# Last expert of a mixture layer computed in two column halves, with the last weight block loaded as two column halves

## The chip, the cores and the metric

The kernel runs on all 8 cores of one Trainium2 chip. Each core computes one batch element by itself; no data goes from core to core. A core has TensorE (PE, matrix products), VectorE (DVE), ScalarE (ACT), GpSimd (POOL) and SyncE (SP), which here issues the DMAs. The time of a run is that of the slowest core, in microseconds (us); lower is better. Before the change it is 482.2 us, the median of three runs (481.84 to 482.31).

## The reference

Two blocks of a gated cross-attention transformer work on `x` (100 rows of 512 per batch element). Each block adds a tanh-gated cross-attention and a tanh-gated feed-forward layer. The last of these layers is a mixture of eight experts, in which every expert picks 24 of the 100 rows:

```python
affinity = softmax(einsum('bsd,ed->bse', x, gate_w)).transpose(0, 2, 1)
gating, idx = top_k(affinity, k)                       # k = 24 rows for each of 8 experts
x_in = x[bidx, idx]
h = silu(x_in @ w_gate[e].T) * (x_in @ w_up[e].T)      # 512 -> 2048
x_e = h @ w_down[e].T                                  # 2048 -> 512
out = zeros_like(x).at[bidx, idx].add(gating[..., None] * x_e)
x = x + tanh(g_ffn[1]) * out                           # what the kernel stores
```

Everything is float32. The weights of the eight experts are 96 MB and are read by every core.

## The kernel before, in words

The trunk (both attentions, the first feed-forward layer) comes first. The change does not touch it. Its first loads, at 1 to 8 us, are quarters of a projection matrix (128 rows of 2 KB each) and of the context (128 rows of 2.9 KB each). The mixture stage follows.

**Pieces.** The weights of the experts are cut into 96 pieces of 1 MB, each a tile of 128 partitions by 2048 floats, so that one partition's row is 8 KB in memory. Each expert has four pairs of `gate` and `up` pieces and four `down` pieces; a pair `p` covers 512 of the 2048 hidden units. `ORDER` lists all pieces in the order in which they are loaded and used; its last four entries are `down` 28 to 31, the four of the last expert. The pieces go into a ring of 22 slots (`NSLOT`). SP issues them in that order (L1082 to L1084, through the helper at L1380), each after TensorE has released the slot's former piece (`w_used`). All go through one hardware queue.

**Products.** `product` (L1139) waits for a piece and makes four matmuls of 32 stationary by 512 moving columns, one for each quarter of the piece's rows, into four groups of 32 partitions of one PSUM bank; in float32 the trace shows each as two records, so a product is "x8". `gate_or_up` products go to the three banks of `gu`; ScalarE and VectorE copy them out (`gate_leaves`, `up_leaves`). `turn` (L1157) brings them with 16 records of 24 columns into the transposed form, summed over the four groups; `silu` on ScalarE and `hidden` on VectorE make `hT` of it.

**Down and combination.** `down` multiplies `hT` with a `down` piece. The four pieces of an expert add up in one bank, `yb` or `rb` in turn; the last expert uses `rb`. After the fourth, ScalarE copies the bank to `y_parts` (`y_sums`, L1239), and TensorE multiplies that with the scatter matrix (`combine`, L1182), which adds the four partition groups, applies the gating and puts each row in its place. All eight experts add up in the bank `ob`. After the last one VectorE scales `ob` and adds it to `x` (L1308), and SP stores `x` (L1086) and waits for the store. A barrier ends the program.

**Order around the end.** Each engine works through its own list of instructions; they meet at semaphores. On TensorE the last entries are: gate 31, the combination of expert 6, turn 30, up 31, down 28, turn 31, down 29, down 30, down 31, the combination of expert 7.

Of the kernel before, what the change touches and what calls it, by code (L numbers as in the profile page):

```python
# [9 lines left out]
ALU = mybir.AluOpType  # L10
# [6 lines left out]
NQ, D, NK = 100, 512, 722  # L17
# [10 lines left out]
NE = 8  # L28
CAP = NQ // NE * 2
ST = 32  # L30
# [47 lines left out]
class Mem:  # L78
# [14 lines left out]
    def sem(self, name):  # L93
        self.sems.append(self.nc.alloc_semaphore(f"{self.tag}_{name}"))
        return self.sems[-1]
# [943 lines left out]
def mixture_stage(nc, S, A, out):  # L1039

    with ExitStack() as ctx:
# [30 lines left out]
        zeros_done = sem("zeros_done")  # L1072
        norm = Norm(nc, S, 0, sem("var_ready"), sem("std_ready"))

        with nc.Block() as block:

            @block.sync
            def _(sp):
                sp.dma_start(gwT[:].rearrange("p c e -> p (c e)"), A["gate_w"]).then_inc(gw_in, 16)
                for n in range(NSLOT - 3, NSLOT):  # L1080
                    S.load_expert_piece(sp, n)
                for n in range(NSLOT, NPIECES):  # L1082
                    sp.wait_ge(w_used, n - NSLOT + 1)
                    S.load_expert_piece(sp, n)  # L1084
                sp.wait_ge(res_ready, 1)
                sp.dma_start(out, S.X[0:NQ, :]).then_inc(S.out_done, 16)  # L1086
                sp.wait_ge(S.out_done, 16)
# [19 lines left out]
            def _(pe):  # L1107
# [62 lines left out]
                def down(n):  # L1170
                    p = ORDER[n][1]
                    e, k = p // PAIRS, p % PAIRS
                    if k == 0 and e >= 2:
                        pe.wait_ge(y_out, e - 1)
                    pe.wait_ge(h_ready, p + 1)
                    product(n, y_banks[e % 2], lambda t: hT[:, p % HT, t, :], k == 0, k == PAIRS - 1)
                    if k == 0 and 1 <= e < NE - 1:
                        combine(e - 1)

                def combine(e):  # L1180
                    pe.wait_ge(y_out, e + 1)
                    nc.tensor.matmul(ob[0:NQ, :], scatter[:, e, :], y_parts[:, e % 2, :], start=(e == 0), stop=(e == NE - 1)).then_inc(comb_mm, 1)  # L1182
# [20 lines left out]
                combine(NE - 1)  # L1203

            @block.scalar
            def _(act):
# [34 lines left out]
                for n, (matrix, p) in enumerate(ORDER):  # L1241
# [7 lines left out]
                    if matrix == "down" and p % PAIRS == PAIRS - 1:  # L1249
                        y_sums(p // PAIRS)  # L1250

            @block.vector
            def _(dve):
# [46 lines left out]
                for n, (matrix, p) in enumerate(ORDER):  # L1300
# [4 lines left out]
                    if matrix == "down" and p == NPAIRS - LAST_DOWNS:  # L1305
                        hidden(NPAIRS - 1)
                dve.wait_ge(comb_mm, NE)
                nc.vector.scalar_tensor_tensor(out=S.X[0:NQ, :], in0=ob[0:NQ, :], scalar=S.tanh_g[0:NQ, 3:4], in1=S.X[0:NQ, :],  # L1308
                                               op0=ALU.mult, op1=ALU.add).then_inc(res_ready, 1)
# [125 lines left out]
```

## Time and profile before

| what | us |
|---|---|
| median of three runs | 482.2 |
| the profiled execution | 482.32 |
| its span on the slowest core (core 1) | 480.3 |
| outside the span | 2.0 |
| spans of the eight cores | 471.7 to 480.3 |

The profiled execution is one run of the program with the hardware profiler on, and its trace is that of every core. "PEclk" and "granted clock" are the share of TensorE's full 2.4 GHz that the chip granted: 1.00 is 2.4 GHz, 0.50 is 1.2 GHz. A DMA share of 1 means that all 16 DMA engines of the core were busy.

### The profile page before, as it was taken

What the parts mean: (1) busy time and instruction counts of PE and PEld (TensorE: products, weight loads), DVE (VectorE), ACT (ScalarE), POOL (GpSimd) and SP (SyncE); (2) the same over time, 40 slices, a digit from 0 to 9 for tenths busy, and PEclk for the clock granted to TensorE, in tenths of its full rate; (3) what the DMA queues carried; (4) which work ended last, traced back from release to release, by engine and by line L of the source; (5) the groups of instructions that cost most, each with busy time, mean ns of one, the idle gap of its engine ahead of it and who ended that gap; (6) DMA issues with size and microseconds to landing.
All of it is one profiled execution on the core that took longest, in us unless ns stands there. A gap on an engine that the chain in (4) does not pass through costs nothing.

```text
span 480.3 us, 7521 instructions; the slowest of 8 cores (471.7 to 480.3 us)
## 1 busy us (share of the span) xinstructions
PE 399.9 (83%) x3189; PEld 238.5 (50%) x3189; DVE 155.3 (32%) x295; ACT 153.6 (32%) x248; POOL 7.6 (2%) x30
## 2 busy tenths in 40 slices
PE   3979998978797878894699999978979789779793
PEld 3975657756376445772355454434324325324440
DVE  2345587756552994123311111101001010010010
ACT  4383464855652684243121221110101101101110
POOL 1000000000001000002000000000000000000000
PEclk9999799999898655788589999966576576675787
DMA  8696254467499601942499999999999999999991
GB/s 207 232 348 230 89 186 167 151 168 251 159 316 338 249 1 41 316 175 93 172 299 320 353 337 343 349 345 338 319 346 342 339 350 348 343 329 334 342 352 70
DMA packets 19452, 124.67 MB, mean 260 GB/s; under 512 B 3084, under 2 KB 3220, under 8 KB 4700
## 3 DMA queue, kind: packets, MB, share of 16 engines
q1 hardware_dynamic: 19420, 124.20, 76.2%
q8 instruction: 25, 0.41, 0.3%
q14 instruction: 7, 0.06, 0.1%
HBM read 123.99 MB, written 0.20 MB: 259 GB/s over the span
## 4 chain that ended last, share of the span: by engine, by line
DMA 34%; PE 16%; DVE 1%; SPq 1%; ACT 1%; issue 1%
DMA ring<-in_moe_gate 27%; PE moe_gu L1144 7%; DMA ring<-in_moe_down 7%; PE moe_fb L1167 5%; PE moe_rb L1144 1%; SPq L1380 1%; PE moe_yb L1144 1%; PE moe_ob L1182 1%; PE moe_gu L1128 1%; PE moe_yb L1116 0%; PE moe_fb L1136 0%; DVE work L1269 0%; PE moe_rb L1111 0%; ACT KT L1221 0%; DVE best L1268 0%
## 5 line engine op out<-in xcount | busy, mean ns | idle before, releaser
L1144 PE MATMUL moe_gu<-ring,xe 128*32 128x512 f32 x512 | 87.5, 768 | 13.8 <-DMA ring<-in_moe_gate 11.2
L1167 PEld LDWEIGHTS moe_fb<-both,KT 128*128 128x128 f32 x512 | 72.7, 226 | 35.4 <-issue 34.1
L1291 DVE COPY KT<-moe_gu 128x512 f32<-128x512 f32 x32 | 22.1, 692 | 199.9 <-PE moe_gu L1144 199.9
L1167 PE MATMUL moe_fb<-both,KT 128*128 128x24 f32 x512 | 76.0, 300 | 0.5 <-ACT KT L1227 0.5
L1227 ACT COPY KT<-moe_gu 128x512 f32<-128x512 f32 x32 | 18.6, 586 | 114.7 <-PE moe_gu L1144 114.7
L489 PE MATMUL trunk_big<-w,ctxT 128*128 128x512 f32 (+1 forms) x144 | 43.0, 447 | 0.0
L1144 PEld LDWEIGHTS moe_gu<-ring,xe 128*32 128x32 f32 x512 | 13.4, 122 | 48.8 <-issue 47.8
L489 PEld LDWEIGHTS trunk_big<-w,ctxT 128*128 128x128 f32 (+1 forms) x144 | 27.6, 201 | 10.9 <-issue 5.0
L1144 PE MATMUL moe_rb<-ring,hT 128*32 128x512 f32 x128 | 21.8, 759 | 8.7 <-DMA ring<-in_moe_down 7.7
L1144 PE MATMUL moe_yb<-ring,hT 128*32 128x512 f32 x128 | 21.8, 758 | 8.0 <-DMA ring<-in_moe_down 8.0
L1233 ACT ACTIVATE sg<-moe_fb 128x96 f32<-128x96 f32 x32 | 8.0, 250 | 58.6 <-PE moe_fb L1167 58.6
L249 ACT ACTIVATE work<-trunk_big 128x1200 f32<-128x1200 f32 x16 | 18.7, 1170 | 24.0 <-PE trunk_big L241 24.0
L699 ACT ACTIVATE tern<-ring,neg_round 128x2048 fp8e4<-128x2048 f32 x12 | 23.9, 1998 | 6.7 <-DVE ring L849 6.7
L513 PE MATMUL trunk_big<-ctxT,w 128*128 128x362 f32 x96 | 18.2, 356 | 8.1 <-ACT ctxT L665 8.1
L627 PE MATMUL trunk_big<-KT,QM 32*100 32x361 f32 x64 | 19.8, 721 | 2.8 <-ACT work L793 2.0
L513 PEld LDWEIGHTS trunk_big<-ctxT,w 128*128 128x128 f32 x96 | 17.9, 211 | 8.1 <-issue 8.1
L486 PE MATMUL trunk_big<-ctxT,w 128*128 128x362 f32 (+1 forms) x96 | 19.2, 340 | 0.0
L881 DVE TENSOR_REDUCE tops<-trunk_big 100x1 f32<-100x722 f32 x16 | 14.1, 905 | 12.0 <-PE trunk_big L536 11.9
L793 ACT ACTIVATE work<-trunk_big,tops 100x722 f32<-100x722 f32 x16 | 13.6, 855 | 12.3 <-DVE tops L985 12.3
L266 PE MATMUL trunk_big<-work,V 128*32 128x100 f32 (+1 forms) x384 | 12.7, 268 | 4.8 <-ACT work L249 4.6
L486 PEld LDWEIGHTS trunk_big<-ctxT,w 128*128 128x128 f32 x96 | 15.5, 188 | 2.0 <-issue 1.1
L274 DVE RECIPROCAL rden<-trunk_big 128x100 f32<-128x100 f32 x8 | 6.3, 782 | 31.5 <-PE trunk_big L266 31.5
(192 smaller groups left out, 408.5 us busy)
## 6 DMA issues: line engine op xcount, KB each, us to landing
ring<-in_moe_gate SPq DMA_DIRECT2D x32, 1024.0 KB, 31.8
ring<-in_moe_up SPq DMA_DIRECT2D x32, 1024.0 KB, 32.4
ring<-in_moe_down SPq DMA_DIRECT2D x32, 1024.0 KB, 32.1
ring<-in_ffn SPq DMA_DIRECT2D x12, 1024.0 KB, 8.5
ring<-in_kv SPq DMA_DIRECT2D x3, 1024.0 KB, 16.9
ring<-in_wq SPq DMA_DIRECT2D x2, 1024.0 KB, 11.7
ring<-in_wo SPq DMA_DIRECT2D x2, 1024.0 KB, 12.5
ring<-in_ctx SPq DMA_DIRECT2D x4, 361.0 KB, 7.2
```

Source lines behind the costliest of these rows:

```text
L249: self.nc.scalar.activation(self.S.ET[:, n % 2].rearrange("p g t q -> p g (t q)"), self.banks[:, :, 0:CHUNKS * NQ], ACT.Exp).then_inc(self ...
L486: last = nc.tensor.matmul(bank[:, 0:cols.stop - cols.start], w[:, sw, i * D + o * P:i * D + (o + 1) * P], ctxT[:, sc, i, cols], start=star ...
L489: last = nc.tensor.matmul(bank[0:SIZES[g], :], ctxT[:, sc, i, g * P:g * P + SIZES[g]], w[:, sw, i * D:(i + 1) * D], start=start, stop=stop)
L513: last = nc.tensor.matmul(unit_bank(u)[:, 0:cols.stop - cols.start], W[0][:, sw, i * D + o * P:i * D + (o + 1) * P], ctxT[:, sc, i, cols], ...
L627: last = nc.tensor.matmul(head_banks(h)[0:NQ, half, 0:KHALF], S.QM[r:r + DH, c, 0, :], KT1[r:r + DH, c, half * KHALF:(half + 1) * KHALF], ...
L699: nc.scalar.activation(tern[:, n, k, :], piece("f", 4 * n + k), ACT.Sign, bias=S.neg_round[:], saturate=False).then_inc(tern_ready, 1)
L793: nc.scalar.activation(S.junk[0:NQ, n % NE_BUF, :].rearrange("p (s k) -> p s k", s=2), head_banks(n)[0:NQ, :, 0:KHALF], ACT.Exp, bias=S.to ...
L881: nc.vector.tensor_reduce(S.tops[0:NQ, h // HPC, h % HPC, 0:1].unsqueeze(2), bank[0:NQ, :, 0:KHALF], axis=AXY, op=ALU.max, negate=True).th ...
L1144: last = nc.tensor.matmul(bank[t * ST:(t + 1) * ST, :], operand(t), w[:, t * BANK:(t + 1) * BANK], start=start, stop=stop)
L1167: last = nc.tensor.matmul(fb[:, p % 2, at:at + CAP], parts[:, 2 * (p % 2) + k, t * P:(t + 1) * P], both[:], start=True, stop=True)
L1227: nc.scalar.copy(parts[:, 2 * (p % 2), :], gu[:, 2 * p % 3, :]).then_inc(gate_out, 1)
L1291: nc.vector.tensor_copy(parts[:, 2 * (p % 2) + 1, :], gu[:, (2 * p + 1) % 3, :]).then_inc(up_out, 1)
```

## The change

Only the last expert and the end of the program are changed.

- The fourth `down` piece of the last expert (piece 95) is loaded by two DMAs in place of one: output columns 0 to 255, then 256 to 511, of each of its four quarters. Each moves 512 KB in rows of 1 KB, 512 rows, and has its own semaphore. Both wait for the same release as the one DMA did.
- The four `down` products of the last expert are made as two halves of 256 moving columns (`last_expert_down`): half 0 into `rb`, half 1 into bank 1 of `gu`. For piece 95 each half waits for its own DMA.
- ScalarE copies half 0 of the sum, VectorE half 1, where ScalarE copied all 512 columns.
- The combination of the last expert is two matmuls of 256 columns into the two banks of `fb`. `ob` now holds experts 0 to 6 only, and VectorE adds it to `x` as soon as that is complete. Then it adds each half of the last expert, and SP stores each half of `x` (100 rows of 1 KB) after its own addition.

```diff
+        HALF = D // 2
+        last_banks = [y_banks[(NE - 1) % 2], gu[:, 1, :]]
...
-                for n in range(NSLOT, NPIECES):
+                for n in range(NSLOT, NPIECES - 1):
                     sp.wait_ge(w_used, n - NSLOT + 1)
                     S.load_expert_piece(sp, n)
-                sp.wait_ge(res_ready, 1)
-                sp.dma_start(out, S.X[0:NQ, :]).then_inc(S.out_done, 16)
-                sp.wait_ge(S.out_done, 16)
+                sp.wait_ge(w_used, NPIECES - NSLOT)
+                for k in range(2):
+                    columns = slice(k * HALF, (k + 1) * HALF)
+                    sp.dma_start(S.expert_place(NPIECES - 1).rearrange("p (t d) -> p t d", t=4)[:, :, columns],
+                                 A["moe_down"][NE - 1, PAIRS - 1].rearrange("p (t d) -> p t d", t=4)[:, :, columns]).then_inc(last_half_in[k], 16)
+                for k in range(2):
+                    sp.wait_ge(res_ready, k + 1)
+                    sp.dma_start(out[:, k * HALF:(k + 1) * HALF], S.X[0:NQ, k * HALF:(k + 1) * HALF]).then_inc(S.out_done, 16)
+                sp.wait_ge(S.out_done, 32)
...
+                def last_expert_down(n, p, k):
+
+                    if k < PAIRS - 1:
+                        pe.wait_ge(*S.expert_piece_in(n))
+                    if k == 0:
+                        pe.wait_ge(up_out, NPAIRS - 1)
+                    for half in range(2):
+                        if k == PAIRS - 1:
+                            pe.wait_ge(last_half_in[half], 16)
+                        w = S.expert_place(n)
+                        for t in range(4):
+                            last = nc.tensor.matmul(last_banks[half][t * ST:(t + 1) * ST, 0:HALF], hT[:, p % HT, t, :], w[:, t * D + half * HALF:t * D + (half + 1) * HALF],
+                                                    start=k == 0, stop=k == PAIRS - 1)
+                        if k == PAIRS - 1:
+                            last.then_inc(last_mm, 1)
+                    if k < PAIRS - 1:
+                        last.then_inc(w_used, 1)
...
-                combine(NE - 1)
+                pe.wait_ge(h_ready, NPAIRS)
+                for half in range(2):
+                    pe.wait_ge(last_y, half + 1)
+                    nc.tensor.matmul(fb[0:NQ, half, 0:HALF], scatter[:, NE - 1, :], y_parts[:, (NE - 1) % 2, half * HALF:(half + 1) * HALF],
+                                     start=True, stop=True).then_inc(last_comb, 1)
...
+                act.wait_ge(comb_mm, NE - 2)
+                act.wait_ge(last_mm, 1)
+                nc.scalar.copy(y_parts[:, (NE - 1) % 2, 0:HALF], last_banks[0][:, 0:HALF]).then_inc(last_y, 1)
...
-                dve.wait_ge(comb_mm, NE)
+                dve.wait_ge(comb_mm, NE - 1)
                 nc.vector.scalar_tensor_tensor(out=S.X[0:NQ, :], in0=ob[0:NQ, :], scalar=S.tanh_g[0:NQ, 3:4], in1=S.X[0:NQ, :],
-                                               op0=ALU.mult, op1=ALU.add).then_inc(res_ready, 1)
+                                               op0=ALU.mult, op1=ALU.add).then_inc(sum_added, 1)
+                dve.wait_ge(last_mm, 2)
+                dve.wait_ge(last_y, 1)
+                nc.vector.tensor_copy(y_parts[:, (NE - 1) % 2, HALF:D], last_banks[1][:, 0:HALF]).then_inc(last_y, 1)
+                dve.wait_ge(sum_added, 1)
+                for half in range(2):
+                    dve.wait_ge(last_comb, half + 1)
+                    columns = slice(half * HALF, (half + 1) * HALF)
+                    nc.vector.scalar_tensor_tensor(out=S.X[0:NQ, columns], in0=fb[0:NQ, half, 0:HALF], scalar=S.tanh_g[0:NQ, 3:4], in1=S.X[0:NQ, columns],
+                                                   op0=ALU.mult, op1=ALU.add).then_inc(res_ready, 1)
```

TensorE at the end of the program before. The names after `ring` are slots of pieces, `moe_rb` and `moe_gu` are PSUM banks, `moe_ob` is the bank of the sum over experts:

```order
L1144 MATMUL moe_gu<-ring_76,xe 32x512 x4
L1144 MATMUL moe_rb<-ring_77,hT 32x512 x4
L1167 MATMUL moe_fb<-both,KT_56 128x24 x8
L1144 MATMUL moe_rb<-ring_78,hT 32x512 x4
L1144 MATMUL moe_rb<-ring_62,hT 32x512 x4
L1144 MATMUL moe_rb<-ring_61,hT 32x512 x4
L1182 MATMUL moe_ob<-V_57,KT_56 100x512
```

The same place in the changed kernel, whose line numbers are later ones:

```order
L1153 MATMUL moe_gu<-ring_76,xe 32x512 x4
L1203 MATMUL moe_rb<-ring_77,hT 32x256 x4
L1203 MATMUL moe_gu<-ring_77,hT 32x256 x4
L1176 MATMUL moe_fb<-both,KT_56 128x24 x8
L1203 MATMUL moe_rb<-ring_78,hT 32x256 x4
L1203 MATMUL moe_gu<-ring_78,hT 32x256 x4
L1203 MATMUL moe_rb<-ring_62,hT 32x256 x4
L1203 MATMUL moe_gu<-ring_62,hT 32x256 x4
L1203 MATMUL moe_rb<-ring_61,hT 32x256 x4
L1203 MATMUL moe_gu<-ring_61,hT 32x256 x4
L1236 MATMUL moe_fb<-V_57,KT_56 100x256 x2
```

Each of the four down products has become two of half the columns, into `rb` and `gu`, and the one combination has become two; nothing else on TensorE has another place.

VectorE at the end, before and then changed (`KT_56` holds the copies out of `gu`, `V_57` is `y_parts`):

```order
L1291 COPY KT_56<-moe_gu 128x512
L1297 TENSOR_TENSOR hT<-sg,moe_fb 128x4x24
L1291 COPY KT_56<-moe_gu 128x512
L1297 TENSOR_TENSOR hT<-sg,moe_fb 128x4x24 x2
L1308 SCALAR_TENSOR_TENSOR x<-moe_ob,tanh_g,x 100x512
```

```order
L1328 COPY KT_56<-moe_gu 128x512
L1334 TENSOR_TENSOR hT<-sg,moe_fb 128x4x24 x2
L1345 SCALAR_TENSOR_TENSOR x<-moe_ob,tanh_g,x 100x512
L1349 COPY V_57<-moe_gu 128x256
L1354 SCALAR_TENSOR_TENSOR x<-moe_fb,tanh_g,x 100x256 x2
```

The addition of 512 columns keeps its place behind the last `hidden` but now waits for expert 6 only; behind it stand the copy of half 1 and the two half additions.

## Rows read from the trace of the kernel before

**Rows 1.** The page's first section: span, busy time of each engine.
```profile
span 480.3 us, 7521 instructions; the slowest of 8 cores (471.7 to 480.3 us)
PE 399.9 (83%) x3189; PEld 238.5 (50%) x3189; DVE 155.3 (32%) x295; ACT 153.6 (32%) x248; POOL 7.6 (2%) x30
```

**Rows 2.** Spans and mean granted clocks of two other cores.
```profile
core 0: 479.1 us, clock 0.818
core 2: 477.9 us, clock 0.817
```

**Rows 3.** Chain that ended last, core 1, last 50 us: start, length, what.
```profile
439.46 31.98 DMA ring<-in_moe_down
471.44 0.14 issue
471.58 1.10 PE moe_rb L1144 x8
...
472.70 0.59 ACT V L1239
...
473.34 2.01 PE moe_ob L1182 x2
...
475.38 0.75 DVE x L1308
```

**Rows 4.** Timeline, core 1: start, length, engine, line, operation, [idle before <-releaser].
```profile
429.96 12.78 SPq L1380 DMA_DIRECT2D ring<-in_moe_down  x4
...
459.66 1.13 PE L1182 MATMUL moe_ob<-V,KT 128*100 128x512 f32 x2
...
463.55 0.69 DVE L1291 COPY KT<-moe_gu 128x512 f32<-128x512 f32 x1 [4.61 <-PE moe_gu L1144]
...
467.12 0.25 ACT L1233 ACTIVATE sg<-moe_fb 128x96 f32<-128x96 f32 x1 [4.35 <-PE moe_fb L1167]
467.40 0.26 DVE L1297 TENSOR_TENSOR hT<-sg,moe_fb 128x96 f32<-128x96 f32 x1 [3.00 <-ACT sg L1233]
...
471.58 1.06 PE L1144 MATMUL moe_rb<-ring,hT 128*32 128x512 f32 x8 [1.40 <-DMA ring<-in_moe_down]
...
476.15 0.33 SPq L1086 DMA_DIRECT2D out<-x  x1
```

**Rows 5.** Core 1 by stretches: busy times, then granted clock, DMA share, GB/s.
```profile
4.00:8.00 4.00, 0.00 (x0) 0.00 (x0) 0.69 (x1) 1.41 (x2) 0.00 (x0) 1.00 0.97 305
436.00:466.00 30.00, 25.46 (x147) 12.42 (x146) 3.41 (x8) 3.34 (x8) 0.00 (x0) 0.72 0.99 339
466.00:469.50 3.50, 2.47 (x22) 1.32 (x25) 0.26 (x1) 0.25 (x1) 0.00 (x0) 1.00 1.00 419
...
472.70:473.30 0.60, 0.00 (x0) 0.00 (x0) 0.00 (x0) 0.58 (x1) 0.00 (x0) 1.00 0.00 0
473.30:475.40 2.10, 2.00 (x2) 0.38 (x2) 0.02 (x1) 0.00 (x0) 0.00 (x0) 0.52 0.00 0
477.00:478.00 1.00, 0.00 (x0) 0.00 (x0) 0.00 (x0) 0.00 (x0) 0.00 (x0) 0.50 0.59 170
```

**Rows 6.** Timeline of core 0, its last product, combination and store.
```profile
469.55 1.93 PE L1144 MATMUL moe_rb<-ring,hT 128*32 128x512 f32 x8 [1.41 <-DMA ring<-in_moe_down]
472.18 2.03 PE L1182 MATMUL moe_ob<-V,KT 128*100 128x512 f32 x2 [0.70 <-ACT V L1239]
475.03 0.33 SPq L1086 DMA_DIRECT2D out<-x  x1
```

**Rows 7.** Timeline of core 2, the same place.
```profile
466.55 4.59 PE L1144 MATMUL moe_rb<-ring,hT 128*32 128x512 f32 x24
471.87 1.10 PE L1182 MATMUL moe_ob<-V,KT 128*100 128x512 f32 x2 [0.72 <-ACT V L1239]
473.79 0.33 SPq L1086 DMA_DIRECT2D out<-x  x1
```

**Rows 8.** SP's longest waits, core 1: who waited for whom, total us, times, longest.
```profile
SPq L1075 <- DMA out<-x: 2.2, 1, 2.2
```

More of the change, by code:

```diff
@@ L1072, in mixture_stage @@
         zeros_done = sem("zeros_done")
+        last_half_in, last_mm, last_y, last_comb, sum_added = [sem(f"last_half_in{k}") for k in range(2)], sem("last_mm"), sem("last_y"), sem("last_comb"), sem("sum_added")
+        HALF = D // 2
+        last_banks = [y_banks[(NE - 1) % 2], gu[:, 1, :]]
         norm = Norm(nc, S, 0, sem("var_ready"), sem("std_ready"))
@@ L1175, in down @@
                     pe.wait_ge(h_ready, p + 1)
+                    if e == NE - 1:
+                        last_expert_down(n, p, k)
+                        return
                     product(n, y_banks[e % 2], lambda t: hT[:, p % HT, t, :], k == 0, k == PAIRS - 1)
-                    if k == 0 and 1 <= e < NE - 1:
+                    if k == 0 and 1 <= e:
                         combine(e - 1)
+                def last_expert_down(n, p, k):
[14 more added lines that the diff above has]
+                        last.then_inc(w_used, 1)
                 def combine(e):
                     pe.wait_ge(y_out, e + 1)
-                    nc.tensor.matmul(ob[0:NQ, :], scatter[:, e, :], y_parts[:, e % 2, :], start=(e == 0), stop=(e == NE - 1)).then_inc(comb_mm, 1)
+                    nc.tensor.matmul(ob[0:NQ, :], scatter[:, e, :], y_parts[:, e % 2, :], start=(e == 0), stop=(e == NE - 2)).then_inc(comb_mm, 1)
                 pe.wait_ge(xe_low, 1)
@@ L1248, in _ @@
                         silu(NPAIRS - 1)
-                    if matrix == "down" and p % PAIRS == PAIRS - 1:
+                    if matrix == "down" and p % PAIRS == PAIRS - 1 and p < NPAIRS - 1:
                         y_sums(p // PAIRS)
+                act.wait_ge(comb_mm, NE - 2)
+                act.wait_ge(last_mm, 1)
+                nc.scalar.copy(y_parts[:, (NE - 1) % 2, 0:HALF], last_banks[0][:, 0:HALF]).then_inc(last_y, 1)
             @block.vector
```

## The prediction

> **What bounds the kernel now.** I read the page first. TensorE is busy for 83% of the span [rows 1], but that is a mean over stages and says nothing of the end, where the whole change lies. The chain that ended last does [rows 3]: on core 1, the slowest of the eight [rows 2], its last 41 us are one DMA of a down piece followed by a string of single steps. The stretches [rows 5] say that the DMA engines work at a share of 0.99 from 436 to 466 us, at 339 GB/s, so in this stage the arrival of weights sets the pace; in the last 3.5 us of loading the rate is 419 GB/s. What follows the last arrival has nothing beside it. From the landing at 471.44 to the issue of the store at 476.15 are 4.71 us: issue 0.14, product 1.10, gap 0.02, ScalarE copy 0.59, gap 0.04, combination 2.01, gap 0.02, addition 0.75, and 0.02 to the store [rows 3, 4]. From there to the end of the span are 4.15 us (480.3 - 476.15). The profiled execution took 482.32 us, 2.0 outside its span; that is 0.1 above the median of 482.2, and I count from it.
>
> The clock matters in this string. On core 1 the granted clock is 1.00 (2.4 GHz) during the copy and 0.52 in the stretch of the combination [rows 5]: it falls to 1.2 GHz at about 473.3 us, after TensorE stood idle on both sides of a single product. Core 0 ran both its last product (1.93) and its combination (2.03) slowly, and took 5.62 from the landing (469.41, which is 0.14 ahead of the product) to the store at 475.03; core 2 ran the combination in 1.10 [rows 6, 7]. So the product is 1.06 or 1.93 and the combination 1.10 or 2.02. The difference of the two levels is the streaming part at the high one: 0.87 of the product, 0.92 of the combination, with 0.19 and 0.18 fixed. Halves of 256 columns are then 0.62 or 1.06 for the product (0.44 or 0.87 of streaming, 0.19 fixed) and 0.64 or 1.10 for the combination.
>
> **The change, part by part.**
>
> *The half columns on VectorE and ScalarE.* A VectorE operation out of PSUM takes 0.69 for 512 columns and 0.26 for 96 [rows 4], which is 1.03 ns a column; the 0.75 addition becomes 0.75 - 0.26 = 0.49, and the copy 0.69 - 0.26 = 0.43. ScalarE: 0.59 and 0.25 give 0.38.
>
> *The string after the second half of piece 95 has landed.* Issue 0.14; product of half 1, 0.62; gap 0.02; then TensorE need not wait for any copy of half 1, because the combination of half 0 stands first. Its copy by ScalarE follows the product of half 0. The first half lands about 1.2 us earlier (half of 1 MB at 419 GB/s), so product 0.62 and copy 0.38 fit ahead of the second landing. During that combination VectorE copies half 1 (0.43 against 0.64), so the second combination follows directly, and the first addition runs beside it. Two combinations back to back cost 1.10 if the second's weight load is hidden and 1.28 if not: I take 1.2, or 2.1 at the low clock. Last: gap 0.02, addition of half 1 in 0.49, 0.02 to the store. Sum: 0.14 + 0.62 + 0.02 + T + 0.02 + 0.49 + 0.02 = 1.31 + T.
>
> *The clock in it.* With the same landing the combinations would run from about 472.2 to 473.4, where core 1 still had the high level. Whether it lasts, given the later landing below, I can't read off; I take the first high and the second low, T = 0.64 + 1.0 = 1.64, and keep 1.2 and 2.1 as ends. The string is 2.95 in place of 4.71: 1.76 gained, between 1.3 and 2.2.
>
> *The load in rows of 1 KB.* Piece 95 goes as 1024 rows of 1 KB in place of 128 of 8 KB, 64 rows on each DMA engine. No row of this kind is in the trace. The nearest loads are those of 4 to 8 us, in rows of 2 and 2.9 KB: 305 GB/s at a share of 0.97, which is 8% under the 339 at 0.99 of the 8 KB rows [rows 5]. Counted as a cost of each row, 2.4 KB at 19.7 GB/s an engine takes 122 ns and at 21.4 GB/s 112 ns: 10 ns a row, or 0.6 us for 64 rows less 8. The start of the program has other reasons to be slow, so the lower bound is nothing. I take 0.4. The far end is the store: 200 KB in rows of 2 KB went at 170 GB/s with a share of 0.59 [rows 5], 288 GB/s at full share, 114 ns a row against 78 at 419 GB/s. Its excess of 36 ns would make 64 rows 2.3 us longer; a full 114 ns for each 1 KB row would make them 64 x 0.114 = 7.3 in place of 2.5, so 4.8 longer.
> The Trainium skill, Advanced Engine Details and Errata, section Clock Domains, gives 42 to 43 ns for an unobstructed 1 KiB descriptor; by it the 64 rows are 2.7 us, 0.2 over the 2.5 of now. No row here shows such a transfer.
>
> *Its issue.* The last four issues took 12.78 us, about 3.2 each, and ended at 442.7 [rows 4], while the store's took 0.33: the queue is full and takes a piece as one leaves. An issue that ends 28.7 us ahead of its landing has some nine pieces ahead of it. If room is counted in rows, two halves of 512 rows need that of eight pieces, and the last half is taken in with about two pieces still ahead, 5 us or so. The queue doesn't run dry, and SP has nothing else to issue then. Nothing, then; if the estimate is out by two pieces, it is up to 1 us, which the range covers.
>
> *More and smaller instructions ahead.* Down 28 to 30 also go in halves. If the fixed 0.19 isn't hidden between the halves, each is that much longer. On cores 0 and 1 TensorE waits 1.4 us for piece 95 [rows 4, 6], which covers it. On core 2 it doesn't wait at all: 24 records in 4.59 us [rows 7], so there up to 0.6 is added, against 0.89 saved behind the product (2.65 from 471.14 to 473.79, now 1.2 + 0.02 + 0.49 + 0.02 = 1.73, almost all of it the wait for the copy). Core 2 ends 2.4 earlier than core 1 [rows 2] and doesn't matter.
>
> *The early addition.* `ob` is complete with the combination at 459.66 [rows 4]; VectorE takes it behind the last `hidden` (467.66), 0.75 to 468.4, three microseconds ahead of its next work. It costs nothing; if it had to stand behind the landing it would be 0.75.
>
> *The store.* At 170 GB/s its 200 KB take 1.2 us of the 4.15 [rows 5]. Half the bytes in half-length rows: 0.6 saved if rows cost by their bytes, nothing if by their number, and 0.3 lost if the first store is still draining when the second comes, which is 0.5 to 1.1 us after it. I take 0.3 saved.
>
> **Sum.** Core 1: 4.71 - 2.95 = 1.76, less 0.4 for the load, plus 0.3 for the store: 1.7 us. Core 0 at the low clock: 5.62 against 0.14 + 1.06 + 0.02 + 2.1 + 0.53 = 3.85, so 1.8 - 0.4 + 0.3 = 1.7, and with a span of 479.1 [rows 2] it stays below core 1. 482.32 - 1.7 = **480.6**.
>
> **Rivals.**
> *The halves don't stream like one piece.* The second half pays a time of its own between the transfers, or the 36 ns excess of the store's rows, or the clock is low in the whole string. For it: a DMA of small rows has never been in this place. Against it: full pieces, each 32 us from issue to landing [rows 3], go through at 339 and 419 GB/s, 3.1 and 2.5 us each [rows 5], so fixed costs overlap. With the store as measure (0.33 of issue and a wait of 2.2 [rows 4, 8], of which the bytes are 1.2), some 1.2 us would be fixed; the gain is 1.7 + 0.4 - 1.2 = 0.9, with the low clock 0.4. Time 481.3 to 482.6, centre 481.8.
> The Trainium skill, DMA: Bandwidth & Descriptors, section Bandwidth, says to batch DMAs to 1 MiB or more for three quarters of the peak; by that rule two of 512 KB are worse than one, and this rival is what it would look like here.
> *Rows bound by their number (slower).* Piece 95 takes 114 ns for each of the 64 rows of an engine: landing 4.8 later, gain elsewhere 1.8 + 0.3, result 482.32 + 2.7 = 485.0. It turns slower than before from 70 ns a row (2.0 us more). For it: the store's rows. Against: those are writes to HBM on 10 engines, and the reads at 4 to 8 us show 122 ns for 2.4 KB, nearly all of it bytes.
> *More than forecast.* The high clock holds for both combinations, the rows cost nothing and the store saves 0.6: 2.2 + 0.6 = 2.8 at most, time 479.5 to 480.0.
> *The change doesn't help the slowest core.* Another core with a later arrival or a bound TensorE sets the end; by core 2 the gain is still 0.9 + 0.3 less up to 0.6, and cores vary by more than that. Time about 481.7, counted with the first rival.
>
> **How the numbers follow.** A measurement of this kernel tells 0.2% (1.0 us, so below 481.2 or above 483.2) from no change. Forecast, 480.0 to 481.2: 0.50. More than forecast: 0.10. First rival and the other core: 0.27, nearly all within 0.2%. Slower rival: 0.13. So faster 0.60, same 0.27, slower 0.13. The range: up to 482.5 it takes in the first rival, down to 479.5 the larger gain; only the slower rival and the tails are left out.
>
> **What would show it.** In the changed profile, the gap from the landing of the second half to the second store should be near 3.0 us, with no wait of TensorE for ScalarE or VectorE between the last product and the second combination. The two halves should land 1.2 to 1.5 us apart, and the last stretch of loading should move near 400 GB/s at full share; if it moves 250 or less, rows are dear and the forecast fails. The first addition should end before 470. The forecast would also be wrong if the last issue reached into the last 5 us before the landing, or if the end came from a core whose TensorE is never idle.

## The result, and the profile after

| | before | changed |
|---|---|---|
| median of 22 runs each, taken in turn (us) | 482.93 | 480.63 |
| ratio | 1 | 0.9957, 95% interval 0.9937 to 0.9978 |
| profiled execution (us) | 482.32 | 481.79 |
| its span on the slowest core (us) | 480.3 | 479.1 |

The ratios here and below leave out the executions in which one die was slow at a low granted clock; the medians include them. The ratio is a gain of 2.1 us, between 1.1 and 3.0; 1.7 was forecast. A second series of the same kernel (a2, below) gave 0.998 (0.995 to 1.001), a gain of 1.0. With the six series of its variants (e1, e2, e2b, e6, e6b, e9) these are eight ratios of kernels with the split string, 0.9956 to 0.9997 with a mean of 0.9973, which is 1.3 us: the 2.1 stands at the upper side of them. Single executions of one kernel differ by more than the effect (the changed one from 478.1 to 485.0), since the slowest of eight cores is a different one in each. What the change does is therefore read from the strings of single cores, which at one clock level repeat to a few hundredths of a microsecond, and only its size from the times.

The spans of the changed kernel and of two of its cores (span, mean granted clock):

```profile
span 479.1 us, 7598 instructions; the slowest of 8 cores (472.3 to 479.1 us)
core 1: 477.9 us, clock 0.831
core 3: 479.1 us, clock 0.825
```

Core 1 of the changed kernel, the last 7 us, answers to [rows 3, 4]: start, length, engine, line, operation, idle time before and its releaser.

```profile
469.05 0.64 PE L1203 MATMUL moe_rb<-ring,hT 128*32 128x256 f32 x8 [1.78 <-DMA ring<-in_moe_down]
469.48 0.64 PE L1203 MATMUL moe_gu<-ring,hT 128*32 128x256 f32 x8
470.55 0.64 PE L1203 MATMUL moe_rb<-ring,hT 128*32 128x256 f32 x8 [0.44 <-DMA ring<-in_moe_down]
471.31 0.37 ACT L1287 COPY V<-moe_rb 128x256 f32<-128x256 f32 x1 [4.75 <-PE moe_rb L1203]
471.85 0.64 PE L1203 MATMUL moe_gu<-ring,hT 128*32 128x256 f32 x8 [0.66 <-DMA ring<-in_moe_down]
472.42 1.29 PE L1236 MATMUL moe_fb<-V,KT 128*100 128x256 f32 x4
472.56 0.42 DVE L1349 COPY V<-moe_gu 128x256 f32<-128x256 f32 x1 [5.06 <-PE moe_gu L1203]
473.21 1.03 DVE L1354 SCALAR_TENSOR_TENSOR x<-moe_fb,tanh_g,x 100x256 f32<-100x256 f32 x2 [0.22 <-PE moe_fb L1236]
473.72 0.85 SPq L1095 DMA_DIRECT2D out<-x  x2
```

Both halves of piece 95 have their own wait (0.44 and 0.66). The combinations (x4) start at 472.42, inside the tail of the last product: TensorE waits for no copy. The copies of 0.37 and 0.42 lie beside TensorE's work. The second addition ends at 474.24 and the second store is issued then (the x2 ends at 474.57, one issue takes 0.33). From the start of the last product to that issue are 2.39 us, where core 1 took 4.57 before (471.58 to 476.15 in [rows 4]) and core 5, at the high clock throughout, 3.68. Core 5 before:

```profile
467.58 1.07 PE L1144 MATMUL moe_rb<-ring,hT 128*32 128x512 f32 x8 [1.41 <-DMA ring<-in_moe_down]
469.34 1.10 PE L1182 MATMUL moe_ob<-V,KT 128*100 128x512 f32 x2 [0.70 <-ACT V L1239]
471.26 0.33 SPq L1086 DMA_DIRECT2D out<-x  x1
```

Core 3 of the changed kernel, which set its span, is at the low clock:

```profile
469.05 1.08 PE L1203 MATMUL moe_rb<-ring,hT 128*32 128x256 f32 x8 [1.43 <-DMA ring<-in_moe_down]
469.88 1.11 PE L1203 MATMUL moe_gu<-ring,hT 128*32 128x256 f32 x8
470.73 1.11 PE L1203 MATMUL moe_rb<-ring,hT 128*32 128x256 f32 x8
471.81 1.08 PE L1203 MATMUL moe_gu<-ring,hT 128*32 128x256 f32 x8
472.82 2.03 PE L1236 MATMUL moe_fb<-V,KT 128*100 128x256 f32 x4
...
474.88 0.48 DVE L1354 SCALAR_TENSOR_TENSOR x<-moe_fb,tanh_g,x 100x256 f32<-100x256 f32 x1 [0.30 <-PE moe_fb L1236]
```

Here products take 1.08 and the combinations 2.03. TensorE waits 1.43 us for piece 94 and then works without a pause, so the last product is not held up by its load. From the last product to the last issue are 3.55 us (471.81 to 475.36, where the second addition ends), against 5.48 on cores at the low clock before ([rows 6]: 469.55 to 475.03).

The end of the loading on core 1, before (landing at 471.44) and changed (471.71): busy times, granted clock, DMA share, GB/s.

```profile
465.00:470.00 5.00, 3.97 (x36) 2.20 (x32) 0.26 (x1) 0.25 (x1) 0.00 (x0) 1.00 0.92 377
470.00:471.50 1.50, 0.18 (x4) 0.00 (x0) 0.00 (x0) 0.00 (x0) 0.00 (x0) 1.00 0.09 38
```

```profile
466.00:470.50 4.50, 2.34 (x35) 1.08 (x34) 0.92 (x2) 0.25 (x1) 0.00 (x0) 1.00 0.92 302
470.50:471.80 1.30, 0.64 (x8) 0.19 (x8) 0.00 (x0) 0.37 (x1) 0.00 (x0) 1.00 0.14 46
```

At the same DMA share of 0.92 the stretch brings 302 GB/s where 377 came before; how much of that is the short rows, these rows alone don't tell. In both kernels the DMA engines move next to nothing in the last 1.2 to 1.4 us before the landing.

### The profile page after: what moved, and what is told of

Read it like the earlier page. It is cut to its first block, busy times and chain, and to the rows that moved or that the text cites. A ratio compares the mean times of both kernels' runs of the same rounds, so it can differ in the third digit from the quotient of the medians.

```text
span 479.1 us, 7598 instructions; the slowest of 8 cores (472.3 to 479.1 us)
## 1 busy us (share of the span) xinstructions
PE 395.0 (82%) x3223; PEld 238.4 (50%) x3223; DVE 156.8 (33%) x298; ACT 153.6 (32%) x248; POOL 7.6 (2%) x30
## 4 chain that ended last, share of the span: by engine, by line
DMA 34%; PE 16%; DVE 1%; ACT 1%; issue 1%; SPq 0%
DMA ring<-in_moe_gate 27%; DMA ring<-in_moe_down 7%; PE moe_gu L1153 6%; PE moe_fb L1176 5%; PE moe_yb L1153 1%; PE moe_rb L1153 1%; PE moe_gu L1137 1%; SPq L1426 0%; PE moe_ob L1212 0%; PE moe_fb L1236 0%; PE moe_rb L1203 0%; PE moe_gu L1203 0%; PE moe_yb L1125 0%; PE moe_fb L1145 0%; DVE work L1306 0%
## 5 line engine op out<-in xcount | busy, mean ns | idle before, releaser
L1153 PE MATMUL moe_gu<-ring,xe 128*32 128x512 f32 x512 | 82.0, 720 | 17.9 <-DMA ring<-in_moe_gate 16.8
L1176 PEld LDWEIGHTS moe_fb<-both,KT 128*128 128x128 f32 x512 | 70.8, 221 | 32.3 <-issue 30.3
L1176 PE MATMUL moe_fb<-both,KT 128*128 128x24 f32 x512 | 73.9, 295 | 0.5 <-ACT KT L1261 0.5
L489 PE MATMUL trunk_big<-w,ctxT 128*128 128x512 f32 (+1 forms) x144 | 40.7, 428 | 0.1
L489 PEld LDWEIGHTS trunk_big<-w,ctxT 128*128 128x128 f32 (+1 forms) x144 | 26.1, 190 | 10.1 <-issue 4.5
L1153 PE MATMUL moe_rb<-ring,hT 128*32 128x512 f32 x96 | 17.9, 826 | 5.8 <-DMA ring<-in_moe_down 5.8
```

What stands on the lines that cost most here:

```text
L489: last = nc.tensor.matmul(bank[0:SIZES[g], :], ctxT[:, sc, i, g * P:g * P + SIZES[g]], w[:, sw, i * D:(i + 1) * D], start=start, stop=stop)
L1153: last = nc.tensor.matmul(bank[t * ST:(t + 1) * ST, :], operand(t), w[:, t * BANK:(t + 1) * BANK], start=start, stop=stop)
L1176: last = nc.tensor.matmul(fb[:, p % 2, at:at + CAP], parts[:, 2 * (p % 2) + k, t * P:(t + 1) * P], both[:], start=True, stop=True)
```

## The experiments

"String" below is the time from the start of the last product (of its second half, where it has halves) to the issue of the last store, on cores where TensorE waits for the load. "Spacing" is from the start of the product of piece 94 to that of the last of piece 95, on such cores; it is the time that piece 95 takes to arrive. Before: spacing 2.47 (2.46 to 2.48 on six cores), string 3.68 at the high clock and 5.48 at the low one, and 4.1 us from the issue of the store to the end of the span. Changed: spacing 2.70 to 2.83 on five cores and 3.29 on a sixth, string 2.39 and 3.55, and 3.66 (3.63 to 3.74) from the last issue to the end. With halves, a store has been issued when the addition ahead of it ends.

**One load (e1).** Piece 95 comes in one DMA; products, copies and stores in halves as in the changed kernel.

```diff
-                for n in range(NSLOT, NPIECES - 1):
+                for n in range(NSLOT, NPIECES):
...
-                        if k == PAIRS - 1:
-                            pe.wait_ge(last_half_in[half], 16)
```

> The changed kernel, but piece 95 comes in one DMA of 8 KB rows. Theory A (the time is the string after the last landing; small rows cost about 0.3 us of landing): the piece lands about 2.5 us after piece 94 in place of 2.7 to 2.8, but the products of both halves then stand behind the landing, 0.44 us more at the high clock, 0.85 at the low one. From landing to the last store about 3.0 us on cores at the high clock in place of 2.5; the time is 0.2 us above the changed kernel, which can't be told from it. Theory B (the small rows cost a microsecond or more, hidden by a lucky run): piece 95 lands a microsecond earlier than in the changed kernel and the time falls below it, under 0.994 of before.

Ratio 0.9966 (0.9941 to 0.9992). Core 3 of it (low clock):

```profile
466.92 1.08 PE L1195 MATMUL moe_rb<-ring,hT 128*32 128x256 f32 x8 [0.69 <-DMA ring<-in_moe_down]
...
469.39 1.08 PE L1195 MATMUL moe_rb<-ring,hT 128*32 128x256 f32 x8 [0.55 <-DMA ring<-in_moe_down]
470.22 1.11 PE L1195 MATMUL moe_gu<-ring,hT 128*32 128x256 f32 x8
471.26 2.03 PE L1228 MATMUL moe_fb<-V,KT 128*100 128x256 f32 x4
```

The piece arrives 2.47 after piece 94, as before (2.44 to 2.49 on four more cores). Its two half products stand one behind the other, 0.83 for the first. So the split load wins 0.83 at the low clock and pays 0.3 or more for it: a small part of the gain. At the high clock half products start 0.43 apart (469.05 and 469.48 above), and 0.43 is what it wins there; no waiting core of e1 was at the high clock, so the 3.0 of theory A was not seen. The time agrees with theory A and is not under 0.994, as B wanted.

**Two loads alone (e3).** The kernel before, with piece 95 in two DMAs of 256 columns and a product that waits for both.

```diff
-                for n in range(NSLOT, NPIECES):
+                for n in range(NSLOT, NPIECES - 1):
...
+                for k in range(2):
+                    columns = slice(k * D // 2, (k + 1) * D // 2)
+                    sp.dma_start(...[:, :, columns], ...[:, :, columns]).then_inc(last_part_in[k], 16)
```

> The kernel before, with the one edit that piece 95 comes as two DMAs of 256 columns (1 KB rows); the product waits for both. Theory A: it lands 0.25 to 0.35 us later than one DMA would, 2.7 to 2.8 us after piece 94, and nothing is gained: 1.0005 to 1.001 of before. Theory B (the split itself shortens the load, or the gain is a shift of the whole DMA stream): it lands no later and the time is under 0.998 of before.

Ratio 1.0013 (0.9992 to 1.0034). Core 1 of it:

```profile
466.91 1.06 PE L1154 MATMUL moe_rb<-ring,hT 128*32 128x512 f32 x8 [1.14 <-DMA ring<-in_moe_down]
469.69 1.07 PE L1154 MATMUL moe_rb<-ring,hT 128*32 128x512 f32 x8 [1.72 <-DMA ring<-in_moe_down]
```

The spacing is 2.78, and 2.75 to 2.82 on three more cores: 0.3 us for 56 more rows on each DMA engine, 5.4 ns a row. A fifth core has 3.29, as one core of the changed kernel had. In the seven profiles with two DMAs of 1 KB rows for piece 95 alone (the changed kernel, a2, e2, e2b, e3, e5, e6), 37 cores wait for both pieces: 25 have 2.67 to 2.85, the other 12 have 3.04 to 3.76, and the mean is 2.93. One DMA of 8 KB rows took 2.44 to 2.49 on all eleven such cores (six before, five in e1). Two DMAs with short rows thus cost 0.3 on two cores of three, 0.6 to 1.3 on the third, and 0.46 in the mean. That the slow ones shared their HBM with a core still loading would fit e4, below, but no run tests it. The longest, core 4 of e2:

```profile
462.63 0.64 PE L1202 MATMUL moe_rb<-ring,hT 128*32 128x256 f32 x8 [1.07 <-DMA ring<-in_moe_down]
466.39 1.08 PE L1202 MATMUL moe_gu<-ring,hT 128*32 128x256 f32 x8 [0.23 <-DMA ring<-in_moe_down]
```

Theory A in size on four cores of five; the ratio can't tell 1.0006 from 1.

**Half products alone (e5).** As e3, with the product of piece 95 in two halves into one bank, each after its DMA; one copy, one combination, one store.

```diff
+                        for half in range(2):
+                            pe.wait_ge(last_part_in[half], 16)
+                            for t in range(4):
+                                last = nc.tensor.matmul(bank[t * ST:(t + 1) * ST, half * (D // 2):(half + 1) * (D // 2)], operand(t), ...)
```

> The kernel before, with piece 95 in two DMAs and its product in two halves of 256 columns into the same bank, each after its own DMA; one copy, one combination, one store as before. Theory A: of the string only the product shrinks, from 1.06 to 0.64 behind the landing (1.95 to 1.10 at the low clock), less 0.3 for the load: 0.1 to 0.5 us, 0.999 to 1.000 of before. Most of the change's gain then lies in the copy that TensorE no longer waits for (0.6), the half addition (0.25) and the store (0.4). Theory B (the overlap of load and product is the gain): 0.996 of before.

Ratio 0.9982 (0.9958 to 1.0006), which takes in theory A and theory B. Core 1 of it:

```profile
463.55 1.07 PE L1158 MATMUL moe_rb<-ring,hT 128*32 128x512 f32 x8 [0.85 <-DMA ring<-in_moe_down]
466.77 0.64 PE L1152 MATMUL moe_rb<-ring,hT 128*32 128x256 f32 x8 [0.67 <-DMA ring<-in_moe_down]
...
470.04 0.34 SPq L1092 DMA_DIRECT2D out<-x  x1
```

The string is 3.27 on three cores at the high clock, 0.41 less than 3.68, as theory A says. The changed kernel's 2.39 is 0.88 less again: that is what the split of copy, combination and addition brings (forecast for it: 0.65 of copy and gaps, 0.26 of addition, less 0.1 for the second weight load, 0.81).

**One store (e2, e2b).** The changed kernel with `x` stored by one DMA after both additions, twice, the second time beside the changed kernel itself (a2).

```diff
-                for k in range(2):
-                    sp.wait_ge(res_ready, k + 1)
-                    sp.dma_start(out[:, k * HALF:(k + 1) * HALF], S.X[0:NQ, k * HALF:(k + 1) * HALF]).then_inc(S.out_done, 16)
+                sp.wait_ge(res_ready, 2)
+                sp.dma_start(out, S.X[0:NQ, :]).then_inc(S.out_done, 16)
```

> The changed kernel, but x is stored by one DMA of 2 KB rows after both halves. Theory A (the second store is only 50 KB when the end waits for it): from the issue of the store to the end of the span 4.1 us as before, in place of about 3.7 counted from the second issue; 0.4 to 0.5 us slower than the changed kernel, 0.9965 of before. Theory B (the store's time is latency, not bytes): 3.7 us or the same time as the changed kernel.

> One store of x in the changed kernel, a second time, beside the changed kernel itself. Theory A (the store is worth its 0.46 us of trace and no more): 0.001 above the changed kernel of this call, 0.9965 of before or so; the 0.9997 of the first time was spread. Theory B (two stores matter by more than the trace of the end shows): again within 0.999 to 1.001 of before and 0.003 or more above the changed kernel.

> The changed kernel as it is, beside the runs of this call. Both theories: 0.994 to 0.998 of before; of the cores whose TensorE waits for the last half, the string from the start of the last half product to the issue of the last store is 2.4 us at the high clock and 3.55 at the low one.

Ratios: e2 0.9997 (0.9967 to 1.0026), e2b 0.9956 (0.9930 to 0.9982), a2 0.9980 (0.9950 to 1.0010). Core 1 of e2 issues its one store at 471.65, and its span is 475.8:

```profile
469.24 0.64 PE L1202 MATMUL moe_gu<-ring,hT 128*32 128x256 f32 x8 [0.68 <-DMA ring<-in_moe_down]
...
470.59 1.03 DVE L1353 SCALAR_TENSOR_TENSOR x<-moe_fb,tanh_g,x 100x256 f32<-100x256 f32 x2 [0.22 <-PE moe_fb L1235]
471.65 0.34 SPq L1094 DMA_DIRECT2D out<-x  x1
```

From the issue to the end are 4.06 to 4.23 us on all sixteen cores of the two kernels, against 3.52 to 3.74 with two stores (a2 and the changed kernel). So the second store is worth 0.46 us in the trace. The times don't show it: with one store the ratio was once above and once below that of the changed kernel. Theory B of the first run is out by the trace, that of the second by e2b, and the size stays unconfirmed by a time.

**Short rows everywhere (e4).** The kernel before, with all 32 down pieces in two DMAs of 256 columns.

```diff
+            for k in range(2):
+                columns = slice(k * D // 2, (k + 1) * D // 2)
+                sp.dma_start(expert_place(n).rearrange("p (t d) -> p t d", t=4)[:, :, columns],
+                             src.rearrange("p (t d) -> p t d", t=4)[:, :, columns]).then_inc(done, 16)
```

> The kernel before, with each of the 32 down pieces loaded as two DMAs of 256 columns (1 KB rows), on the same semaphore; products, copies and stores as before. Theory A (a row costs 5 ns of its DMA engine, which shows only where the engine and not HBM is the limit): down pieces in the middle of the stage land as before, at 339 GB/s for both cores of a pair, only the last four are 0.3 us later each; 0.5 to 1.5 us slower, 1.001 to 1.003. Theory B (each row costs its 5 ns everywhere): 32 times 0.3 us, 9.6 us slower, 1.02. Theory C (512 rows at a time fill the queue, so that less is in flight): a loss of more than 1 us with gaps in the DMA share of the middle of the stage.

Ratio 1.0339 (1.0313 to 1.0366), 16.4 us or 0.51 for each piece: more than any of the three theories said. Core 1 from 300 to 440 us (busy times, granted clock, DMA share, GB/s), before and then this kernel:

```profile
300.00:440.00 140.00, 117.20 (x652) 53.44 (x648) 13.73 (x33) 15.71 (x36) 0.00 (x0) 0.69 1.00 340
```

```profile
300.00:440.00 140.00, 111.04 (x573) 49.00 (x569) 11.93 (x28) 13.54 (x32) 0.00 (x0) 0.66 1.00 318
```

The DMA share stays 1.00, so there are no gaps (C, as it was put, is out), and the rate falls from 340 to 318. Theory A, by which a row's cost hides behind the shared HBM, is out too. B is right in kind, but under full load of all cores the loss is nearly twice what it is at the end: 0.51 us for 56 rows is 9 ns each. One thing more changed: less was in flight. From issue to landing of a `gate` piece went from 31.8 to 17.7 us (operation, count, size, median us), and no run tells how much of the loss is this and how much the rows:

```profile
ring<-in_moe_gate SPq DMA_DIRECT2D x32, 1024.0 KB, 31.8
```

```profile
ring<-in_moe_gate SPq DMA_DIRECT2D x32, 1024.0 KB, 17.7
```

**Four loads (e7), and the same count of DMAs with long rows (e8, e9).** e7 is e3 with four DMAs of 128 columns. e8 is e4 with each down piece cut by partitions, 64 rows of 8 KB in each DMA. e9 lays piece 95 out half after half, so that each half has rows of 4 KB; it stands on e6, below.

e8, against the kernel before:

```diff
+            for k in range(2):
+                sp.dma_start(expert_place(n)[k * P // 2:(k + 1) * P // 2, :], src[k * P // 2:(k + 1) * P // 2, :]).then_inc(done, 16)
```

e9, against e6 (the place of the halves in the weights as stored is changed to match):

```diff
-                    columns = slice(k * HALF, (k + 1) * HALF)
...
+                    columns = slice(k * PIECE // 2, (k + 1) * PIECE // 2)
+                    sp.dma_start(S.expert_place(NPIECES - 1)[:, columns], A["moe_down"][NE - 1, PAIRS - 1, :, columns]).then_inc(last_half_in[k], 16)
...
+                            at = t * D + half * HALF if k < PAIRS - 1 else (4 * half + t) * HALF
```

> The kernel before, with piece 95 as four DMAs of 128 columns (512-byte rows, 128 on each DMA engine), the product waiting for all. From piece 94 to 95 the kernel before takes 2.47 us, two DMAs with 1 KB rows 2.78. Theory A (time per row, 5.5 ns at this place): 120 rows more than 8 are 0.66 us, 3.1 us apart. Theory B (a fixed 0.15 us for each DMA in the queue): 2.47 + 4 x 0.15 = 3.1 as well if each DMA pays, but 0.3 if only the cut pays: 2.8. Read from cores whose TensorE waits for the piece.

> The kernel before, with each of the 32 down pieces loaded as two DMAs, but cut by partitions: 64 rows of 8 KB each, so that the number of DMAs and their size are those of the kernel with halved columns and the rows are not short. Theory A (a short row costs some 10 ns of its DMA engine): 0.999 to 1.001 of before, 340 GB/s in the middle of the stage, 32 us from issue to landing. Theory B (it is the smaller DMA, or the emptier queue behind it): 1.02 to 1.034, about 320 GB/s.

> The kernel with the extra matmuls behind down 29 and 30, and piece 95 stored half after half in memory and on chip, so that each of its two DMAs has 128 rows of 4 KB in place of 512 of 1 KB. Theory A (rows cost, not the cut): the last half lands 2.5 us after piece 94 in place of 2.75, all else as in the kernel with the extra matmuls; 0.993 to 0.997 of before. Theory B (the cut costs): 2.75 us again and the same time.

e7, core 2: the last two products start 3.28 apart, 3.26 and 3.32 on two more cores; 120 more rows of an engine cost 0.81, 6.8 ns each, somewhat more than forecast. Of theory B the 2.8 is out; a fixed cost for each DMA is settled by e9. e7 was run once, for its trace. (Two other cores had 3.68 and 4.38; why is not known.)

```profile
465.94 1.93 PE L1154 MATMUL moe_rb<-ring,hT 128*32 128x512 f32 x8 [1.53 <-DMA ring<-in_moe_down]
469.22 1.94 PE L1154 MATMUL moe_rb<-ring,hT 128*32 128x512 f32 x8 [1.34 <-DMA ring<-in_moe_down]
```

e8 was meant as the control and is none: ratio 1.2068 (1.2000 to 1.2137), so each of the 32 cut pieces cost some 3.1 us more, about as much as a piece takes. Two stretches of its core 1; which piece was arriving in them the rows don't say:

```profile
343.50:345.50 2.00, 2.00 (x10) 0.34 (x5) 0.00 (x0) 0.16 (x1) 0.00 (x0) 0.50 0.96 320
346.00:354.00 8.00, 4.69 (x23) 2.94 (x23) 0.85 (x2) 0.25 (x1) 0.00 (x0) 0.50 1.02 214
```

With all DMA engines busy the rate falls to 214 GB/s in the second, where the kernel before holds 340. Loads into 64 partitions each are slow for a reason that was not looked for, and e8 says nothing on short rows.

e9 does. Core 4 of it:

```profile
467.38 0.64 PE L1208 MATMUL moe_rb<-ring,hT 128*32 128x256 f32 x8 [1.92 <-DMA ring<-in_moe_down]
...
468.24 1.07 PE L1194 MATMUL moe_gu<-ring,xe 128*32 128x512 f32 x8
469.10 0.64 PE L1208 MATMUL moe_rb<-ring,hT 128*32 128x256 f32 x8
469.80 0.64 PE L1208 MATMUL moe_gu<-ring,hT 128*32 128x256 f32 x8
```

The spacing is 2.42 here and 2.45 or 2.46 on three more cores, as with one DMA, where the same kernel with 1 KB rows (e6) has 2.68 to 2.85 on seven cores and 3.45 on the eighth. So on these four cores the cut into two DMAs costs nothing, and the usual 0.3 is that of the short rows. Two more cores of e9 had 2.80 and 3.41: the larger losses come with 4 KB rows too, and what they are stays open. The ratio of e9 is 0.9971 (0.9939 to 1.0002), which a gain of 0.3 us could not show in.

**Extra matmuls in the waits (e6, e6b).** The changed kernel with one product more behind down 29 and down 30, into a bank that nobody reads.

```diff
+                def filler(n):
+                    w = S.expert_place(n)
+                    for t in range(4):
+                        nc.tensor.matmul(gu[t * ST:(t + 1) * ST, 2, :], xe[:, t, NE - 1, :], w[:, t * BANK:(t + 1) * BANK], start=True, stop=True)
...
+                    if k in (1, 2):
+                        filler(n)
```

> The changed kernel, with four extra matmuls of 512 columns (0.9 us at the high clock) behind down 29 and behind down 30, whose result nobody reads: they fill the wait of TensorE for the next piece. Theory A (the clock falls because TensorE idles between the last pieces): the last half product takes 0.64 and the combinations 1.29 on nearly all cores, 0.3 to 1 us faster than the changed kernel where a core at the low clock was the slowest one, 0.994 of before. Theory B (the low clock of the end comes from the stage before, and cores that are behind are bound by TensorE): the fillers delay these cores by 1.7 us each pair at the low clock, and the time is 0.5 to 2 us above the changed kernel.

> The kernel with the extra matmuls behind down 29 and 30 once more, beside the half-major one. All eight cores again at the high clock in the last products and combinations (0.64 and 1.29), which it would be by chance in few runs; 0.995 to 0.998 of before.

All eight cores of e6 have 0.64 for the last half product and 1.29 for the combinations; so has e9, with 1.11 on one core. Without the extra matmuls 9 of the 32 cores of the changed kernel, a2, e2 and e2b took 1.5 or more for the combinations. Core 6 of e6, the slowest of its profile:

```profile
472.15 1.07 PE L1195 MATMUL moe_gu<-ring,xe 128*32 128x512 f32 x8
473.01 0.64 PE L1208 MATMUL moe_rb<-ring,hT 128*32 128x256 f32 x8
473.97 0.64 PE L1208 MATMUL moe_gu<-ring,hT 128*32 128x256 f32 x8 [0.32 <-DMA ring<-in_moe_down]
474.54 1.29 PE L1243 MATMUL moe_fb<-V,KT 128*100 128x256 f32 x4
```

None of 16 cores fell where 9 of 32 did, which is hardly chance: TensorE's idle time between the last pieces lets the clock fall. (A core can also be at the low clock before these waits, as core 4 of the changed kernel was.) Theory A's clock is right; of theory B, a loss of 2 us is out, one of 0.5 is not. The ratios are 0.9972 (0.9943 to 1.0001) and, beside e9, 0.9985 (0.9955 to 1.0015): not better than the changed kernel by anything that can be measured. No version is shown to beat it. The trace of e6b is not used here.

## Why the prediction was right, and where its terms were off

- **Where the gain comes from: as forecast.** The wait for a copy between last product and combination is gone, the product and the addition behind the landing are halves. At the high clock the string went from 3.68 to 2.39, at the low one from 5.48 to 3.55; e5 and e1 divide it as the sum did. The halves landed 1.30 apart on core 1 (1.2 to 1.5 was the sign) and the first addition ended at 467.5 (before 470).
- **The pieces of the string** met their values: half product 0.64 or 1.08 (0.62, 1.06), copies 0.37 and 0.42 (0.38, 0.43), half addition 0.48 (0.49), both combinations 1.29 or 2.03 (1.2, 2.1). From landing to last issue, with 0.14 of issue, 2.53 at the high clock, where 1.31 + 1.2 = 2.51 was worked out.
- **The clock** was the step that missed for core 1. The forecast took one combination at each level, 2.95. No waiting core of the changed kernel showed that mix: both were high or both low, 2.53 or 3.69. Core 1 had it high and gained 2.2 in this term where 1.76 stood. e6 shows what decides: with the waits filled, no core fell.
- **The load** was 0.4 and measured 0.46 in the mean: 0.3 on 25 of 37 cores, 0.6 to 1.3 on 12. The lower bound of nothing is out by e3. The far end, 114 ns for each row taken from the store, is out as well, and with it the slower rival: a piece of 64 rows on an engine takes 2.77 us on most cores, 43 ns a row, and the longest of all, 3.76 us, is 59 ns a row, under the 70 from which the rival turned slower. The Trainium skill, Advanced Engine Details and Errata, section Clock Domains, has 42 to 43 ns for an unobstructed 1 KiB descriptor; on most cores the trace agrees. The 10 ns a row that was read from the start of the program is near what e4 showed for a loaded chip (9 ns); on most cores the last piece paid 5.4.
- **The rate of the last stretch** was a sign that did not come out: near 400 GB/s at full share was asked for, and 302 at a share of 0.92 was measured. It stayed above the 250 at which the forecast was to fail. The 419 GB/s that the prediction calls the rate of the last 3.5 us of loading is that of a stretch which ends 1.9 us before the landing; from 470.00 on the rate is 38. The 1.2 us worked out from 419 came out at 1.30 all the same.
- **The first rival** was the halves that don't stream. On four cores of six e9 shows halves with 4 KB rows arriving in the time of one piece, so no DMA pays a time of its own there. The Trainium skill's rule to batch to 1 MiB (DMA: Bandwidth & Descriptors, section Bandwidth) did not bind on these four: two of 512 KB behind each other in a full queue took 2.42 to 2.46 us, as one of 1 MB. For the third of the cores that lose 0.6 to 1.3 the rival is not out: e9 has such a core too, with long rows, and the eleven cores with a single DMA have none.
- **The store** was 0.3 and measured 0.46 in the trace: nearer to the 0.6 by bytes than to nothing by rows.
- **The smaller instructions ahead** were put at up to 0.6 for a core that TensorE holds up. They cost nothing that shows: at the high clock the second half product starts 0.43 after the first (469.05 and 469.48 on core 1), and the extra product of 512 columns in e6 takes twice that, 0.86 (472.15 to 473.01). For core 2 the prediction has 0.89 saved where its own numbers give 2.65 - 1.73 = 0.92; nothing hangs on it.
- **The queue** was off by much, without cost. SP was to take in the last half about 5 us ahead of its landing. On core 1 the two issues took 13.06 us from 439.33, so they ended 19.3 us ahead of the landing at 471.7. A half took 6.5 us to issue and a whole piece 3.3, where four times the rows should have taken four times as long: room in the queue doesn't go by the number of rows alone (start and length of three whole pieces' issues, then of the two halves'):

```profile
429.38 9.90 SPq L1426 DMA_DIRECT2D ring<-in_moe_down  x3
439.33 13.06 SPq L1091 DMA_DIRECT2D ring<-in_moe_down  x2
```

- **The slowest core** of the profile was core 3, low in clock and with TensorE at work throughout the last four half products. That is close to a sign that the prediction had named as speaking against it, a core whose TensorE is never idle; core 3 did wait 1.43 us for piece 94. Measured against the cores at the low clock before, its string is 1.93 shorter, since the low clock makes the halves worth more; with 0.4 for the store and up to 0.3 lost for the load that is 2.0 to 2.3. The waiting cores at the high clock gain 1.29 + 0.46 - 0.3 = 1.45, and 0.3 to 1.0 less where the piece took longer. A mixture of such cores explains a gain of about 1 to 2 us; the 2.1 of the first series lies at its upper side, the 1.3 of all eight inside it.
- **Luck.** That 1.7 stands so near the measured times owes something to it. On core 1 the terms measured give 2.18 - 0.33 + 0.49 = 2.34, not 1.7, and the time is that of whichever core is the last; the forecast counted one core at a mixed clock that no waiting core had.

What stays open: why a third of the cores take 3.0 to 4.4 us for the last piece once it is cut, what becomes of e4's loss if as much is in flight as before, and whether the store's 0.46 reaches the time of the slowest core.

## What to carry to other kernels

When the last load is the end of the bound stage, count what stands behind it with nothing beside it, and cut along the output columns, so that half of each step moves ahead of the landing and copies lie beside matmuls. The split of the steps behind the load brought more here (0.88) than the split of the load (0.13 at the high clock, and a loss on cores where the cut load cost more), and a cut load should keep its rows long: a layout with 4 KB rows gave the cut for nothing on four cores of six. An effect of 0.3% of a program on eight cores needs the strings of the single cores; dozens of runs left it uncertain by half.

## What the runs showed of the hardware that was not expected

- Short rows cost more in the kernel in which all down pieces have them and all cores load: 0.51 us for each piece of 1 KB rows in the middle of the stage, or 9 ns for each additional row (340 down to 318 GB/s at a DMA share of 1.00, with less in flight), 5.4 ns at the end on most cores, 6.8 ns for rows of 512 B.
- The kernel with a third of its pieces cut into two loads of 64 partitions took 1.21 times as long, with stretches of 214 GB/s at a DMA share of 1.02.
- The DMA engines of core 1 were nearly idle, at a share of 0.09 and 0.14, in the last 1.2 to 1.4 us before the landing that TensorE waited for. The rate of a stretch does not say when the last piece lands.
- One product of extra matmuls, 1.07 us, in each of the last two waits kept the granted clock at 2.4 GHz on all 16 cores of two profiles; without it 9 of 32 took 1.5 us or more for combinations that take 1.29.
